# Sixteen pairs of projection blocks as seven half-width products each, and five down blocks begun together

### What does this kernel compute?

```python
def attention(x):                         # x: tokens x 2048, 16 heads, D = 64
    q = split_qk(x @ Wq.T) * SCALE        # 32 half heads a token
    k = split_qk(x @ Wk.T)
    v = (x @ Wv.T).reshape(b, n, H, 2 * D)
    att = softmax(q . k)                  # between the heads of one token
    out = (att[:, :, :H, :H] - lam * att[:, :, H:, H:]) . v
    out = out * rsqrt(mean(out * out) + EPS) * (1 - LAM_INIT)
    return out @ Wo.T + bo

def ffn(x):
    h = silu(x @ w_gate) * (x @ w_up)
    h = keep the two largest of every four by magnitude (h)
    return h @ w_down

x = x + attention(layernorm(x))
x = x + ffn(layernorm(x))
```

### Which lines change?

Half A's 32 query and key blocks become 16 pairs. A pair makes two blocks of 128 features by 512 tokens from seven products of eight matmuls with 256 columns each. The four sums of weights a pair (128x1024, float16) are made on VectorE one pair ahead, the four sums of activations during the value blocks. ScalarE makes four copies of 256 columns a pair, and writes the first 256 tokens of both blocks straight into the strided layout; VectorE adds the other 256 tokens, for the first 28 blocks into a staging tile that GpSimd lays out, for the last four straight. Two sets of four banks alternate. Half A's activations and its value, query and key weights are float16 instead of bfloat16. The layer norm of the last four token tiles (half B's) is cut into four pieces a tile, spread from block 5 to block 42, where it had stood in blocks 17 to 29. The loads of half A's residual (four of 1 MB) move from half A's key blocks to half B's query blocks. In half B's quarter 0, five down blocks instead of three begin together; the two more banks are the attention's.

The diff, cut to its core:

```diff
+TOGETHER = (3, 5)
+IN_SPLIT = [n + k for n, hf in DSPLIT.items() for k in range(1, TOGETHER[hf])]
...
-LN1_AT = {4: AT["q", 0, 0] + 1, 5: AT["q", 0, 0] + 4, 6: AT["q", 0, 0] + 9, 7: AT["q", 0, 0] + 12}
+FIRST_T_AT = {8 + k: k for k in range(4)}
+XRES_AT = (3, 6, 9, 12)
+LN1_PIECES = {4: (5, 5, 7, 7), 5: (12, 12, 14, 14), 6: (16, 20, 24, 26), 7: (30, 34, 38, 42)}
+LN1_RSTD = {4: 6, 5: 13, 6: 22, 7: 36}
+LN1_LOAD = {6: 8, 7: 17}
+K_STAGED = 12
+LAID_A = NCH + K_STAGED
...
+TRANSPOSE_AT = {b: next(w for w in range(8, W0) if TILES[w - 8][3] >= LN1_PIECES[b][3] + 2) for b in range(4, 8)}
...
+    q_t = [place("q_t%d" % k, 2048, F16, at=at_x + 4096 * k) for k in range(3)]
+    q_t1 = place("q_t1", 2048, F16, at=at_k + 4096)
+    q_sw = [[place("q_sw%d%d" % (k, j), 1024, F16, at=at_x + 12288 + 6144 * k + 2048 * j) for j in range(3)]
+            for k in range(2)]
+    q_c5 = [place("q_c5%d" % k, 256, F32, at=at_x + 24576 + 1024 * k) for k in range(2)]
+    q_c3 = [place("q_c3%d" % k, 256, F32, at=at_x + 26624 + 1024 * k) for k in range(2)]
+    qst_a = [place("qst_a%d" % k, 256, BF16, at=at_x + 28672 + 512 * k) for k in range(4)]
...
     def bank_of(n):
+        if BLOCKS[n][0] == "d" and 3 <= BLOCKS[n][2] < TOGETHER[BLOCKS[n][1]]:
+            return po[BLOCKS[n][2] - 3]
...
+    def q_weights(r, k):
+        return ws16[TILE_OF[AT["q", 0, 0] + 2 * r + k][0] % NSLOT]
+    def q_sums(r, k):
+        if k == 3:
+            return q_weights(r, 1)[:, 0:1024]
+        return q_sw[r % 2][{1: 0, 2: 1, 4: 2}[k]][:, :]
+    def bank_set(r):
+        return 1 - r % 2
+    def q_acts(which):
+        if which in ("T1", "T2", "T3", "T4"):
+            return {"T1": q_t1, "T2": q_t[0], "T3": q_t[1], "T4": q_t[2]}[which][:, :].rearrange("p (c t) -> p c t", c=8)
+        row, col = int(which[0]) - 1, int(which[1]) - 1
+        t = act16[0][:, :].rearrange("p (c t) -> p c t", c=NCH)
+        return t[:, 8 * row:8 * (row + 1), 256 * col:256 * (col + 1)]
+    def q_out(r, k, col):
+        m = 2 * r + k
+        if col == 1 and staged_in_q(m):
+            return qst_a[m % 4][:, :]
+        out = (qt if m < NCH else kt)[0][:, :].rearrange("p (t h) -> p h t", h=H)
+        return out[:, m % NCH, 256 * col:256 * (col + 1)]
...
-                dst = ws16[w % NSLOT] if kind in "gu" else w_slot(w)
-                e.dma_start(dst[:, :], w_dram[kind][i]).then_inc(w_in[w % NSLOT], 16)
+                first = kind in "qkv" and BLOCKS[TILES[w][2]][1] == 0
+                dst = ws16[w % NSLOT] if first or kind in "gu" else w_slot(w)
+                e.dma_start(dst[:, :], (w_first if first else w_dram)[kind][i]).then_inc(w_in[w % NSLOT], 16)
...
-                if kind == "q":
-                    e.wait_ge(qk_ev, qk_count(n))
-                    e.tensor_copy(qt[hf][:, :].rearrange("p (t h) -> p h t", h=H)[:, i], qst[i % 2][:, :]
-                                  ).then_inc(q_lay, 1)
+                if kind == "q" or (kind == "k" and hf == 0 and staged_in_q(NCH + i)):
+                    laid = (qt if kind == "q" else kt)[hf][:, :].rearrange("p (t h) -> p h t", h=H)[:, i]
+                    if hf == 0:
+                        e.wait_ge(qk_dv, qk_count(n))
+                        e.tensor_copy(laid[:, 256:512], qst_a[i % 4][:, :]).then_inc(q_lay, 1)
+                    else:
+                        e.wait_ge(qk_ev, qk_count(n))
+                        e.tensor_copy(laid, qst[i % 2][:, :]).then_inc(q_lay, 1)
...
                         e.wait_ge(qk_ev, 32 * (ah + 1))
+                        e.wait_ge(qk_dv, 32)
+                        e.wait_ge(q_lay, LAID_A)
...
-                if kind == "k" and hf == 0 and i % 4 == 3:
-                    b = i // 4
-                    e.wait_ge(blk_mm, n + 1)
+                if kind == "q" and hf == 1 and i in XRES_AT:
+                    b = XRES_AT.index(i)
+                    e.wait_ge(a_mm, 7 * 16)
+                    e.wait_ge(qk_dv, 32)
+                    e.wait_ge(q_lay, LAID_A)
                     e.dma_start(x1[0][:, 2048 * b:2048 * (b + 1)], x_d[0, b]).then_inc(xr_in[0], 16)
...
+            def split_block(r):
+                s = bank_set(r)
+                w1, w2 = q_weights(r, 0), q_weights(r, 1)
+                def group(bank, weights, acts, start):
+                    for c in range(8):
+                        ins = e.matmul(bank[:, 0:256], weights[:, 128 * c:128 * (c + 1)], acts[:, c],
+                                       start=(start and c == 0), stop=(c == 7), skip_group_check=True)
+                    ins.then_inc(a_mm, 1)
+                for k in range(2):
+                    w = TILE_OF[AT["q", 0, 0] + 2 * r + k][0]
+                    e.wait_ge(w_in[w % NSLOT], 16 * (w // NSLOT + 1))
+                if r < 2:
+                    e.wait_ge(v_ev, 15)
+                    e.wait_ge(l1_ev, 8)
+                else:
+                    e.wait_ge(qk_ev, 2 * (r - 1))
+                    e.wait_ge(qk_dv, 2 * (r - 1))
+                if r == 1:
+                    for bank in (be[0], ga[0]):
+                        e.matmul(bank[:, 0:256], w1[:, 0:128], q_acts("11")[:, 0], start=True, stop=True)
+                group(al[s], w1[:, 0:1024], q_acts("11"), True)
+                e.wait_ge(a_sw, 4 * r + 1)
+                e.wait_ge(a_ts, 2)
+                group(ep[s], q_sums(r, 1), q_acts("T1"), True)
+                e.wait_ge(a_cp, 4 * r + COPY_P1)
+                e.wait_ge(a_sw, 4 * r + 2)
+                e.wait_ge(a_ts, 3)
+                group(be[s], q_sums(r, 2), q_acts("T2"), False)
+                group(al[s], w1[:, 1024:2048], q_acts("21"), False)
+                e.wait_ge(a_cp, 4 * r + COPY_U2)
+                e.wait_ge(a_sw, 4 * r + 3)
+                group(be[s], q_sums(r, 3), q_acts("T3"), False)
+                e.wait_ge(a_sw, 4 * r + 4)
+                group(ga[s], q_sums(r, 4), q_acts("22"), False)
+                e.wait_ge(a_cp, 4 * r + COPY_U3)
+                e.wait_ge(a_ts, 4)
+                group(be[s], w2[:, 1024:2048], q_acts("T4"), False)
             def dense(n):
                 kind, hf, i = BLOCKS[n]
                 bank = bank_of(n)
                 tiles = TILE_OF[n]
-                if n >= 3:
+                if kind in "qk" and hf == 0:
+                    if i % 2 == 0:
+                        split_block((n - AT["q", 0, 0]) // 2)
+                    return
+                if n >= 3 and split_of(n - 3) is not None:
+                    e.wait_ge(qk_ev, 30)
+                    e.wait_ge(qk_dv, 30)
+                elif n >= 3:
...
-            def down_three(n):
+            def down_together(n):
                 hf = BLOCKS[n][1]
                 early = [0, 1, 2, 3, 4, 5, 8, 9, 10, 11, 12, 13]
                 for part, last in ((early, False), ([6, 7, 14, 15], True)):
                     e.wait_ge(msk, 4 * hf + (4 if last else 3))
-                    for m in range(n, n + 3):
+                    for m in range(n, n + TOGETHER[hf]):
                         w = TILE_OF[m][0]
                         if not last:
-                            e.wait_ge(*emptied(m - 3))
+                            e.wait_ge(*(emptied(m - 3) if m < n + 3 else (a_ap, 32)))
...
+            def split_out(r, k):
+                bank, product = ((al, P2), (be, P4))[k]
+                e.wait_ge(a_mm, 7 * r + product)
+                e.activation(q_out(r, k, 0), bank[bank_set(r)][:, 0:256], AF.Copy).then_inc(qk_ev, 1)
+            def split_copies(r):
+                s = bank_set(r)
+                e.wait_ge(a_mm, 7 * r + P1)
+                if r >= 2:
+                    e.wait_ge(qk_ev, 2 * (r - 1))
+                elif r == 0:
+                    e.wait_ge(v_ev, 16)
+                e.activation(be[s][:, 0:256], al[s][:, 0:256], AF.Copy).then_inc(a_cp, 1)
+                if r >= 1:
+                    split_out(r - 1, 1)
+                e.wait_ge(a_mm, 7 * r + P5)
+                if r >= 2:
+                    e.wait_ge(qk_dv, 2 * (r - 1))
+                e.activation(q_c5[s][:, :], ep[s][:, 0:256], AF.Copy).then_inc(a_cp, 1)
+                e.wait_ge(a_mm, 7 * r + P6)
+                e.activation(ga[s][:, 0:256], be[s][:, 0:256], AF.Copy).then_inc(a_cp, 1)
+                e.wait_ge(a_mm, 7 * r + P7)
+                e.activation(q_c3[s][:, :], be[s][:, 0:256], AF.Copy).then_inc(a_cp, 1)
+                split_out(r, 0)
+                if r == 15:
+                    split_out(r, 1)
...
+            def ln1_piece(b, k):
+                if k < 2:
+                    ln1_stats(b, range(2 * k, 2 * k + 2))
+                else:
+                    ln1_norm(b, slice(1024 * (k - 2), 1024 * (k - 1)))
...
+            def first_act_sum(k):
+                if k == 0:
+                    e.wait_ge(l1_ev, 8)
+                else:
+                    e.wait_ge(a_ts, k)
+                out, a, b = (("T3", "22", "12"), ("T1", "12", "11"), ("T2", "22", "T1"), ("T4", "21", "T2"))[k]
```

(125 more changed lines are left out.)

8 lines of the change are left out of this document (5 added, 3 removed).

### What did one profiled run look like?

The page is one execution under the profiler, slowest core; times in us unless marked ns, Lnnn a source line. Parts: engine busy times, 40 slices in busy tenths (PEclk is TensorE's granted clock), DMA queues, the critical chain, the costliest instruction groups (busy, mean ns, idle before and its releaser), DMA issues.

```text
span 1715.2 us, 26505 instructions; the slowest of 8 cores (1706.5 to 1715.2 us)
## 1 busy us (share of the span) xinstructions
PE 1676.6 (98%) x8780; PEld 770.6 (45%) x8876; DVE 1022.0 (60%) x1568; ACT 489.6 (29%) x712; POOL 204.7 (12%) x269
## 2 busy tenths in 40 slices
PE   6999999999999999999999999999999999999998
PEld 3444444444444444444444444444444444444443
DVE  4040266388775465435367778557777755878755
ACT  3125565523453111000122223122222212222211
POOL 1171334310100101001000000210000111000021
PEclk9999999999999999999999999999999999999999
DMA  9597768676857657446522226982223686222296
GB/s 293 186 247 236 226 189 235 202 229 206 252 173 234 196 152 203 149 152 197 154 98 74 99 75 199 234 230 95 78 99 99 202 238 199 78 95 77 84 253 226
DMA packets 96436, 297.69 MB, mean 174 GB/s; under 512 B 19888, under 2 KB 20144, under 8 KB 94384
## 3 DMA queue, kind: packets, MB, share of 16 engines
q1 hardware_dynamic: 79312, 236.20, 46.1%
q0 software_dynamic: 16992, 59.78, 10.9%
HBM read 247.71 MB, written 37.75 MB: 166 GB/s over the span
## 4 chain that ended last, share of the span: by engine, by line
PE 91%; DVE 4%; DMA 3%; issue 2%; ACT 1%; SPq 0%; DVEq 0%; POOL 0%; ACTq 0%; POOLq 0%
PE pd L638 35%; PE pd L690 17%; PE lg L690 14%; PE po L690 10%; PE pm L690 7%; PE pd L624 5%; DMA ws<-wd 1%; DMA x1A<-xt 1%; DVE tcb L985 1%; DMA kd<-kB 1%; PE lg L586 1%; PE pd L556 0%; PE po L597 0%; PE pd L654 0%; PE pm L605 0%
## 5 line engine op out<-in xcount | busy, mean ns | idle before, releaser
L638 PE MATMUL pd<-act,ws 128*128 128x512 bf16 (+1 forms) x2524 | 559.3, 380 | 4.4 <-issue 2.0
L638 PEld LDWEIGHTS pd<-act,ws 128*128 128x128 bf16 (+1 forms) x2560 | 249.0, 98 | 297.7 <-issue 2.9
L532 POOL DMA_DIRECT2D acc<-stg x64 | 34.7, 542 | 570.5 <-DVE stg L1143 502.6
L624 PE MATMUL pd<-ws,act 128*128 128x512 bf16 x437 | 97.7, 379 | 0.9 <-issue 0.4
L690 PE MATMUL po<-act,ws 128*128 128x512 f16 x384 | 90.7, 379 | 0.0
L690 PE MATMUL pd<-act,sw 128*128 128x512 f16 x384 | 90.7, 379 | 0.0
L690 PE MATMUL lg<-actt,ws 128*128 128x512 f16 x384 | 90.7, 379 | 0.0
L690 PE MATMUL pm<-act,ws 128*128 128x512 f16 x384 | 90.7, 379 | 0.0
L690 PE MATMUL pd<-actt,ws 128*128 128x512 f16 x384 | 90.7, 379 | 0.0
L638 PE MATMUL pd<-hid,ws 128*128 128x512 bf16 x406 | 89.9, 379 | 0.5
L1224 DVE TENSOR_TENSOR hid<-gs,pd 128x512 bf16<-128x512 f32 x32 | 21.9, 685 | 94.1 <-PE pd L638 94.1
(11 more groups left out here) (212 smaller groups left out, 2428.5 us busy)
## 6 DMA issues: line engine op xcount, KB each, us to landing
ws<-wg SPq DMA_DIRECT2D x80, 512.0 KB, 4.3
ws<-wu SPq DMA_DIRECT2D x80, 512.0 KB, 4.3
ws<-wd SPq DMA_DIRECT2D x80, 512.0 KB, 5.9
ws<-wv SPq DMA_DIRECT2D x48, 512.0 KB, 6.2
stg<-acc SPq DMA_DIRECT2D x96, 256.0 KB, 8.0
ws<-wq SPq DMA_DIRECT2D x32, 512.0 KB, 6.1
ws<-wk SPq DMA_DIRECT2D x32, 512.0 KB, 5.5
ws<-wo SPq DMA_DIRECT2D x32, 512.0 KB, 5.2
```

What stands on the lines that cost most here:

```text
L532: e.dma_start(dst, stg[STG_SLOT[t]][:, :]).then_inc(st_out[STG_SLOT[t]], 16)
L624: ins = e.matmul(bank[:, :], act[hf][:, tok:tok + 128], w_slot(w)[:, 512 * (c % 4):512 * (c % 4 + 1)], start=(c == 0), stop=(c == NCH - 1))
L638: ins = e.matmul(bank[:, :], lhs[:, 128 * c:128 * (c + 1)], rhs, start=(c == 0), stop=(c == NCH - 1))
```

### How fast was the old version?

| what | before |
|---|---|
| time, median of 3 runs (lowest, highest) | 1717.28 us (1715.94, 1768.77) |
| the profiled execution's own time | 1716.58 us |
| its span on the slowest core | 1715.2 us (the eight: 1706.5 to 1715.2) |
| PE busy | 1676.6 us, 98% of the span, 8780 instructions |
| DVE busy | 1022.0 us, 60% |
| ACT busy | 489.6 us, 29% |
| POOL busy | 204.7 us, 12% |
| chain that ended last | PE 91%, DVE 4%, DMA 3%, issue 2%, ACT 1% |
| granted TensorE clock, eight cores | 0.998 to 1.000 |

### What was predicted before the run?

The prediction took TensorE to bound the kernel where the change acts. Its terms, -13.8 (narrower matmuls) + 2.4 (waits in pairs) - 2.0 (mask wait covered), gave -13.4 us, or 1,704 us, with 8 chances in 10 for 1,699 to 1,713.

### What happened to the run time?

New time over old: 0.9941, so faster.

The changed kernel takes 1708.28 us (median of 5 runs, lowest 1705.26), the kernel before 1717.28. The ratio is 0.9941, 95% interval 0.9926 to 0.9956, so about 10 us less, with 1,704 forecast and 1,699 to 1,713 as the range. The ratios leave out executions in which the cores of a die ran at a lower granted clock (one of the five here, with 1881.44 us). In the profiled execution the eight cores lie 11.6 us apart, where they had lain 8.7 us apart.

What follows compares the result with a forecast made beforehand.

Steps and rivals of the forecast that it cites:

- main term: Half A's query and key blocks: 896 matmuls of 256 columns at half cost take 96.5 us, not 110.3, gaining 13.8 us.
- The waits inside a pair: Between first and fifth product, ScalarE's copy is ready at about 3.5 us, wanted at 3.45; 0.15 us a pair, 2.4 in all.
- Sums slowed by GpSimd, a pair ahead: GpSimd's strided copies, 1.2 us each, can slow VectorE's sums, but those run a pair ahead; no cost counted.
- Five down blocks: Half B: 12.9 us of work before the last mask instead of 7.7 covers the 2.02 us wait, gaining 2.0 us.
- The strongest way to the other side: ScalarE, VectorE and GpSimd hold TensorE over a microsecond a pair, residual loads beside attention's; 1,722 us; slower by over 2%: 0.01.
- the forecast 13.4: Whole kernel: summed gain of 13.4 us from narrower matmuls, waits in the pairs and the covered mask wait, giving 1,704 us.

### Why was the prediction right in its main term and what it left out?

**The main cause.** The gain comes from the smaller number of matmul columns: on a core that no late load disturbs, the sixteen pairs take 101.3 us where the 32 blocks took about 110.3, which is 9.0 of the 12.8 us by which this core became shorter (1708.2 to 1695.4 us). The prediction said that 256-column matmuls would cost half of the wide ones, with the weight loads hidden. They start every 109 ns against 215.5 for the wide ones, so that held within 1.2 us: 896 of them take 97.7 us and not 96.5.

**The waits inside a pair: right engine, wrong copy, size too small.** The prediction put 0.15 us a pair, 2.4 us in all, on the fifth product, behind ScalarE's strided write and two copies. The fifth product starts on time. It is the third that is late: it needs the copy of the first product, one product's length is all the slack it has, and that length has been halved (0.87 us) while the copy fell only from 0.58 to 0.37 us. It starts 1.04 us after the second, 0.17 late, and small delays at the other copies bring the pair to 6.31 us, against 6.10 for its 56 matmuls. Over the stage the waits come to 101.3 less 97.7, or 3.6 us, where 2.4 were forecast. With the 1.2 us of the wider spacing the pairs fall 2.4 us short of the forecast.

**Sums slowed by GpSimd, a pair ahead.** This held. The sum beside GpSimd's copy takes 1,000 ns against 683 alone, and TensorE waits for none of them.

**Five down blocks: the wait held, its price was too small.** The prediction counted the 2.02 us wait for the last mask and nothing behind it. The wait is gone, and with three blocks begun together it is back at 2.01 us, on cores that end about 2 us later. But in the kernel before, the granted clock had fallen behind this wait on five of the eight cores, and the next twelve matmuls took 4.4 us instead of 2.75. So the five blocks gave 2.2 us on cores whose clock had held and 3.9 on a core where it had not.

**The step that was missing.** The sum reads one core and adds engines; it has no term for the DMA transposes of half B's activations, which the change moves into and right behind the value blocks. There a DMA transpose of a 128x2048 tile, issued right behind four value tiles and beside a 1 MB load, held the sync queue, which also issues the weight loads, for up to 18.7 us (1.9 to 6.5 us before, on all cores), and on three of eight cores in the profiled execution the first query weights came 2.2 to 6.3 us late. The held queue is only a part of it: one core with the queue held for 13.2 us did not wait, and the cores that waited were those on which the DMA engines moved 93 to 191 GB/s from 60 to 78 us, against 226 to 274 on the five that did not. On the worst core the granted clock then stood at 0.50 for the stretch from 85 to 90 us, which cost 2.5 us more. That core ended at 1707.0 us and four undisturbed ones at 1695.4 to 1697.0. With these two transposes replaced by plain copies of the same bytes the kernel took 1703.87 us (ratio to the kernel before 0.9917, 0.9897 to 0.9937) instead of 1708.28 (0.9941, 0.9926 to 0.9956), and in the profiled execution no core stopped in the pairs; with the transposes kept but set behind the first pairs and away from the 1 MB load it took 1704.06 us (0.9923, 0.9908 to 0.9937). So the transposes cost about 4 us, by these two runs. The intervals overlap, so the size is uncertain; that the transposes stop TensorE is carried by the traces. Both runs had been expected at 1,697 to 1,700 us, and both missed by 4 us: the slowest cores still had waits of 2 to 3 us for half B's keys, down weights or value weights, at 330 us and later, far behind these transposes. Moving only the transposes (0.9947), or only the other load (0.9949), moved the stop to another place and gained nothing.

**The strongest way to the other side.** The prediction's case for a slower kernel had the newly loaded engines hold TensorE for over a microsecond a pair, and the residual loads beside the attention's loads. The engines held it for 0.2 us a pair, and with the residual loads moved no core waited more than 0.5 us for half A's keys.

**Where the number was lucky.** On the undisturbed core the gain of 12.8 us came within 0.6 of the forecast 13.4 because two misses cancelled: the pairs gave 2.4 us less than forecast, the down blocks 1.9 us more. The transposes, at about 4 us, are the largest part of why the slowest core gained about 10.

**What stays open.** Why a transpose behaves so under load isn't shown, only that it does, and more on some cores than on others in one execution. Nor is it shown what TensorE lacked when it stopped in the middle of a product; it was at the same matmul of the program on five cores in three executions, which points to something tied to that place in the program. The Trainium skill, page "Advanced Engine Details and Errata", section "X-Bar Transpose (TRN2)", calls transposing DMAs as fast as ordinary ones and expects 350 to 400 GB/s. An estimate from that page for the 512 KB is about 1.4 us; the measured landings are 4.2 us at best and 30.7 at worst, so the measurement decides against it here.

### What carries over to other kernels?

A change in what TensorE does also moves what stands in the DMA queues; look at where every transfer lands after the move, above all at transposes in the same queue as weight loads, and read all cores, since one core's stop is the kernel's time. When the unit of work between two dependent steps is halved, the fixed part of a copy isn't: look for the hand-over whose slack is one unit, not for the engine with the longest queue. Price a wait with what the clock does behind it: read the matmuls right after the wait, on every core. Keep transposes away from large loads, in time and not only in order.

### What was not expected of the hardware?

- A DMA transpose of a 128x2048 2-byte tile landed after 4.2 us in the quietest case and after 15.5 to 30.7 us where it stood right behind four value tiles and beside a 1 MB load; in the worst case the DMA engines were for some 7 us mostly busy at 20 to 100 GB/s, and ordinary 128 KB stores beside it took 20.1 us to land.
- TensorE stood for 4.76 us between two matmuls of one product with nothing to wait for that the trace shows, while a transpose filled the DMA engines. On five cores in three runs such stops, of 1.2 to 4.8 us, came at the same matmul. What it lacked isn't shown.
- After idle stretches of 6.3 and 4.8 us the granted clock was 0.50 in the next 5 us, so that a stop costs more than its length. After one of 2.02 us it fell on five cores of eight, where the next twelve matmuls took 4.4 us instead of 2.75, and not on the other three.
- ScalarE's copy of 256 columns took 0.37 us, but 0.74 us in the one place where it follows a strided write.
